# Differential attention: the two maps joined by a product with a diagonal in the turn

**Profiler page.** One profiled execution on the slowest core, in us unless ns is written; L12 is line 12 of the kernel. 1 busy time (PEld: TensorE's weight loads), 2 busy tenths in 40 slices (PEclk: granted clock), 3 DMA queues, 4 the chain that ended last, 5 costly groups with the idle time before them and its releaser, 6 DMA issues. The chain is left out here.

```text
span 1501.9 us, 19767 instructions
## 1 busy us (share of the span) xinstructions
PE 1277.7 (85%) x6081; PEld 697.0 (46%) x6082; DVE 1092.7 (73%) x2494; ACT 868.5 (58%) x1876; POOL 345.9 (23%) x234
## 2 busy tenths in 40 slices
PE   4888888888888877599999958989899999999953
PEld 2344444444544444466999822346224623453332
DVE  5999989998999999541222247653887588757898
ACT  3999989999999999323111106532554156416621
POOL 2212100220022000012000056810771077008500
PEclk8999979997999899769999969999999999999976
DMA  7678843683478342276655450110011001100100
GB/s 224 190 222 228 209 132 128 175 225 107 146 190 210 113 137 89 93 262 207 205 165 184 137 188 2 29 29 14 1 29 29 28 0 28 28 14 1 29 1 28
DMA packets 105728, 167.37 MB, mean 111 GB/s; under 512 B 8872, under 2 KB 63224, under 8 KB 104368
## 3 DMA queue, kind: packets, MB, share of 16 engines
q1 hardware_dynamic: 100352, 158.67, 35.5%
q0 software_dynamic: 1984, 4.72, 1.0%
q10 hardware_dynamic: 3312, 3.02, 0.6%
HBM read 130.74 MB, written 10.47 MB: 94 GB/s over the span
## 5 line engine op out<-in xcount | busy, mean ns | idle before, releaser
L456 ACT ACTIVATE a_prob<-a_prob,a_neg_max 128x512 f32<-128x512 f32 x512 | 368.3, 728 | 19.9 <-DVE a_neg_max L578 19.0
L578 DVE CUSTOM_DVE_ANT_0 a_prob<-a_bank,a_mask 128x512 f32<-128x512 f32 x512 | 332.1, 675 | 2.1 <-PE a_bank L350 2.1
L350 PE MATMUL a_bank<-a_k_packed,a_q_packed 96*128 96x512 bf16 x512 | 189.8, 406 | 85.2 <-DVE a_neg_max L578 68.4
L596 DVE SCALAR_TENSOR_TENSOR a_attn<-a_prob,a_coef 128x512 f32<-128x512 f32 x256 | 198.3, 775 | 16.4 <-PE a_bank L350 12.5
L1736 ACT ACTIVATE c_prob<-c_prob 128x1024 f32<-128x1024 f32 x128 | 135.0, 1056 | 122.2 <-DVE c_prob L1862 121.5
L1862 DVE TENSOR_SCALAR c_prob<-c_scores 128x1024 f32<-128x1024 f32 x128 | 153.5, 1211 | 55.1 <-PE c_scores L1435 53.6
L359 PE MATMUL a_bank<-ident,a_attn 128*128 128x128 f32 x1024 | 167.3, 288 | 7.1 <-ACT a_attnT L464 5.8
L359 PEld LDWEIGHTS a_bank<-ident,a_attn 128*128 128x128 f32 x1024 | 126.6, 147 | 99.4 <-issue 58.0
L1382 POOL TENSOR_TENSOR c_key_sum<-c_key_sum,c_prob 128x1024 f32<-128x1024 f32 x64 | 151.9, 2374 | 8.8 <-POOL c_key_sum L1382 4.0
L1435 PE MATMUL c_scores<-c_qT,kT 64*128 64x512 f32 x512 | 136.7, 644 | 18.1 <-DVE c_prob L1862 13.9
L464 ACT COPY a_attnT<-a_bank 128x512 f32<-128x512 f32 x256 | 148.7, 582 | 5.5 <-PE a_bank L359 5.1
(11 more groups left out here) (287 smaller groups left out, 1783.7 us busy)
## 6 DMA issues: line engine op xcount, KB each, us to landing
a_mask<-in_mask_Bx16xSxS_ff_dram SPq DMA_DIRECT2D x64, 1024.0 KB, 5.4
b_w<-in_L_ffn_W_dram SPq DMA_DIRECT2D x24, 1024.0 KB, 4.9
a_k_packed<-a_part SPq DMA_DIRECT2D x96, 128.0 KB, 5.4
a_q_packed<-a_part SPq DMA_DIRECT2D x96, 128.0 KB, 5.7
b_w_all<-in_L_ffn_W_dram SPq DMA_DIRECT2D x8, 1024.0 KB, 12.5
c_recip_b<-c_recip_d SPq DMA_DIRECT2D x14, 512.0 KB, 5.6
x_sorted<-zeros SPq DMA_DIRECT2D x24, 128.0 KB, 5.5
b_x_slots<-x_sorted SPq DMA_DIRECT2D x24, 128.0 KB, 2.9
```

The lines of the kernel that those rows point to most:

```text
L350: pe.matmul(score_ps[n % 4][:, :], q_packed[:, hm, q * P:(q + 1) * P], k_packed[:, hm, :], start=True, stop=True).then_inc(S["scores"], 1)
L456: act.activation(tile, tile, ACT.Exp, bias=neg_max[:, h % 2, q, m:m + 1], scale=-1.0, accum_out=row_sum[:, h % 2, m, q:q + 1]).then_inc(S[ ...
L578: dve.tensor_tensor_reduce(prob[:, h % 2, q, m, :], score_ps[(u * MAPS + m) % 4][:, :], mask[:, h % 2, q, :], -1.0, 3.0e38, ALU.add, ALU.m ...
L596: dve.scalar_tensor_tensor(out=attn[:, h % 2, q, :], in0=prob[:, h % 2, q, 1, :], scalar=coef[:, h % 2, q:q + 1], in1=prob[:, h % 2, q, 0, ...
```

**Timings so far.**

- median of 3 runs: 1502.83 us (1498.61 to 1502.96)
- the profiled execution: 1503.66 us, span 1501.9 us
- busy over the span: TensorE, VectorE, ScalarE, GpSimd: 1277.7, 1092.7, 868.5, 345.9 us
- busy from 100 to 500 us, four stretches of 100 us: VectorE: 95.60, 95.82, 95.14, 98.03 us
- the same: ScalarE: 94.76, 94.61, 93.09, 95.39 us
- the same: TensorE: 86.21, 86.55, 85.02, 86.91 us
- the same: granted TensorE clock, as a share: 0.94, 0.93, 0.88, 0.97
- TensorE from 100 to 600 us, lines L309, L316, L328 and L377 (projections, output, turn of the output): 25.4 + 25.0, 13.2, 11.6, 27.4 us busy
- GpSimd from 100 to 600 us, L285, one subtraction of 128 x 512: 1157 ns

**Task.**

```python
    def _L0_xattn_ref(query, key, value, attn_mask, W_q, W_k, W_v, W_o, ..., rms_scale):
        B, S, D = (2, 512, 256); H = 16; DH = D // H; SCALE = 1.0 / np.sqrt(DH)
        q1, q2 = (q[..., :DH], q[..., DH:])
        k1, k2 = (k[..., :DH], k[..., DH:])
        lam = jnp.exp(jnp.sum(lambda_q1 * lambda_k1, -1)) - jnp.exp(jnp.sum(lambda_q2 * lambda_k2, -1)) + LAMBDA_INIT
        s1 = jnp.einsum('bhqd,bhkd->bhqk', q1, k1) * SCALE + attn_mask
        s2 = jnp.einsum('bhqd,bhkd->bhqk', q2, k2) * SCALE + attn_mask
        attn = jax.nn.softmax(s1, axis=-1) - lam * jax.nn.softmax(s2, axis=-1)
        out = jnp.einsum('bhqk,bhkd->bhqd', attn, v)
        rms = jnp.sqrt(jnp.mean(out * out, axis=-1, keepdims=True) + EPS)
        out = out / rms * rms_scale * (1.0 - LAMBDA_INIT)
        return out.transpose(0, 2, 1, 3).reshape(b, s, H * DH) @ W_o
...
    x = x + _L0_xattn_ref(_layernorm(x), ctx_1024, ctx_1024, mask, ...)      # 4 batches, 512 tokens
    x = x + _L0_ffn_ref(_layernorm(x), ...)       # 8 experts, the best one of each token
    x = x + _L1_xattn_ref(_layernorm(x), ctx_1024, ...)
    x = x + _L1_ffn_ref(_layernorm(x), ...)
```

**Modification.** VectorE no longer joins the maps. GpSimd makes, for each head, four diagonal matrices of 128 x 128 with the coefficients of the four row tiles (`diagonals`). TensorE turns the first map with the transpose as before and adds, in the same PSUM region, the product of the second map with the diagonal: 16 such float32 matmuls for each head. The copies out of the turn's banks are shared: ScalarE copies the even turns, VectorE the odd ones. `prob` becomes a ring of 11 units in place of two heads' worth, freed by the turns of a whole head; `attn` is gone, the lags are shorter and the projections lie in other units.

```diff
-        prob = sb("prob", [P, 2, TOK_TILES, MAPS, SEQ])
-        raw_w = prob[:, 1, 0:2, :, :]
-        attn = sb("attn", [P, 2, TOK_TILES, SEQ])
+        PROBS = 11
+        prob = sb("prob", [P, PROBS, MAPS, SEQ])
+        raw_w = prob[:, TOK_TILES:TOK_TILES + 2, :, :]
+        diag = sb("diag", [P, 2, TOK_TILES, P])
...
-        COEF, COMBINE, TURN, COPY, VALUES, COPY_VALUES, TURN_OUT, GATHER = 5, 6, 11, 11, 16, 15, 18, 18
-        OUT_SQUARES, OUT_ROOT, OUT_NORM, NEXT_XN = 14, 15, 16, 28
-
-
-
-        PLAN = [(1, "qk", 6, 0), (5, "qk", 7, 0), (12, "v", 0, 0), (14, "v", 1, 0),
+        COEF, TURN, COPY_EVEN, COPY_ODD, VALUES, COPY_VALUES, TURN_OUT, GATHER = 5, 8, 7, 8, 12, 11, 14, 14
...
+        PLAN = [(1, "qk", 6, 0), (8, "v", 0, 0), (10, "v", 1, 0), (13, "qk", 7, 0),
...
+        def prob_of(b, n):
+
+            return (b * UNITS + n) % PROBS
...
+                def diagonals(b, h, w):
+
+                    g = b * HEADS + w // TOK_TILES
+                    pool.wait_ge(S["coef_ready"], g + 1)
+                    if g >= 2:
+                        pool.wait_ge(S["turned"], (g - 1) * TOK_TILES)
+                    pool.tensor_tensor(diag[:, h % 2, :, :], ident[:, :].rearrange("p (a n) -> p a n", a=1).broadcast_to([P, TOK_TILES, P]),
+                                       coef[:, h % 2, :].rearrange("p (q a) -> p q a", a=1).broadcast_to([P, TOK_TILES, P]), ALU.mult
+                                       ).then_inc(S["diag_ready"], 1)
+
                 def body(b, u, first, last, tail):
+                    if (s := stage(u, COEF, first, tail)) and s[1] == 0:
+                        diagonals(b, s[0], s[2])
...
                 def turn(b, h, k, w):
+                    n = b * UNITS + w
                     if k == 0:
-                        pe.wait_ge(S["combined"], (b * HEADS + w // TOK_TILES + 1) * TOK_TILES)
-                    if not (isinstance(b, int) and b == 0 and w < 2):
-
-                        pe.wait_ge(S["attnT_ready"], b * UNITS + w - 1)
+                        pe.wait_ge(S["diag_ready"], n // TOK_TILES + 1)
+                    if n >= 2:
+
+                        pe.wait_ge(S["attnT_odd" if k % 2 else "attnT_even"], n // 2)
                     for q in range(TOK_TILES):
-                        mm = pe.transpose(turn_ps[w % 2][:, q * P:(q + 1) * P], attn[:, h % 2, q, k * P:(k + 1) * P], ident[:, :])
+                        at = prob_of(b, w - k + q)
+                        turned = turn_ps[k % 2][:, q * P:(q + 1) * P]
+                        pe.matmul(turned, prob[:, at, 0, k * P:(k + 1) * P], ident[:, :], start=True, stop=False, is_transpose=True)
+                        mm = pe.matmul(turned, prob[:, at, 1, k * P:(k + 1) * P], diag[:, h % 2, q, :], start=False, stop=True)
                     mm.then_inc(S["turned"], 1)
...
-                    act.copy(attnT[:, place(h, k), :], turn_ps[w % 2][:, :]).then_inc(S["attnT_ready"], 1)
+                    act.copy(attnT[:, place(h, k), :], turn_ps[w % 2][:, :]).then_inc(S["attnT_even"], 1)
...
-                    if (s := stage(u, COPY, first, tail)):
+                    if (s := stage(u, COPY_EVEN, first, tail)) and s[1] % 2 == 0:
...
-                    if not (isinstance(b, int) and b == 0 and u < 2 * TOK_TILES):
-
-                        dve.wait_ge(S["combined"], (b * HEADS + u // TOK_TILES - 2) * TOK_TILES + u % TOK_TILES + 1)
+                    if b * UNITS + u >= PROBS:
+
+                        dve.wait_ge(S["turned"], ((b * UNITS + u - PROBS) // TOK_TILES + 1) * TOK_TILES)
...
-                def combine(b, h, q, w):
-                    if q == 0:
-                        dve.wait_ge(S["coef_ready"], b * HEADS + w // TOK_TILES + 1)
-                    if q == 0 and not (isinstance(b, int) and b == 0 and w < 2 * TOK_TILES):
-
-                        dve.wait_ge(S["turned"], b * UNITS + w - TOK_TILES)
-                    dve.scalar_tensor_tensor(out=attn[:, h % 2, q, :], in0=prob[:, h % 2, q, 1, :], scalar=coef[:, h % 2, q:q + 1],
-                                             in1=prob[:, h % 2, q, 0, :], op0=ALU.mult, op1=ALU.add).then_inc(S["combined"], 1)
+                def copy_turned(b, h, k, w):
+                    n = b * UNITS + w
+                    if k == 3 and n >= TOK_TILES:
+
+                        dve.wait_ge(S["values"], n // TOK_TILES)
+                    dve.wait_ge(S["turned"], n + 1)
+                    dve.tensor_copy(attnT[:, place(h, k), :], turn_ps[k % 2][:, :]).then_inc(S["attnT_odd"], 1)
...
-                    if mixed:
-                        combine(b, *mixed)
...
+                    if moved and moved[1] % 2:
+                        copy_turned(b, *moved)
```

More of the change, by code:

```diff
@@ L137, in diff_attention @@
                  "xn_ready in_turned in_copied qk_mm part1 part2 part3 packed0 packed1 v_mm v_copied "
-                 "scores masked exp combined coef_ready rest_ready turned attnT_ready values value_copied out_turned gathered "
+                 "scores masked exp coef_ready diag_ready rest_ready turned attnT_even attnT_odd values value_copied out_turned gathered "
                  "ms_ready rms_ready on_ready on_turned oT_ready wo_mm x_added dve_own").split()
@@ L146, in diff_attention @@
         BLOCKS = HEADS // 2
-        COEF, COMBINE, TURN, COPY, VALUES, COPY_VALUES, TURN_OUT, GATHER = 5, 6, 11, 11, 16, 15, 18, 18
-        OUT_SQUARES, OUT_ROOT, OUT_NORM, NEXT_XN = 14, 15, 16, 28
-        PLAN = [(1, "qk", 6, 0), (5, "qk", 7, 0), (12, "v", 0, 0), (14, "v", 1, 0),
+        COEF, TURN, COPY_EVEN, COPY_ODD, VALUES, COPY_VALUES, TURN_OUT, GATHER = 5, 8, 7, 8, 12, 11, 14, 14
+        OUT_SQUARES, OUT_ROOT, OUT_NORM, NEXT_XN = 10, 11, 12, 28
+        PLAN = [(1, "qk", 6, 0), (8, "v", 0, 0), (10, "v", 1, 0), (13, "qk", 7, 0),
                 (21, "turn_o", 0, -1), (23, "turn_o", 1, -1), (25, "out", 0, -1), (28, "out", 1, -1),
@@ L158, in diff_attention @@
         START = [("in", 0), ("in", 1), ("in", 2), ("in", 3), ("qk", 0), ("qk", 1)]
-        FIRST_PLAN = [(1, "qk", 2, 0), (5, "qk", 3, 0), (8, "qk", 4, 0), (12, "v", 0, 0), (14, "v", 1, 0),
+        FIRST_PLAN = [(1, "qk", 2, 0), (5, "qk", 3, 0), (8, "v", 0, 0), (10, "v", 1, 0), (13, "qk", 4, 0),
                       (17, "qk", 5, 0), (21, "qk", 6, 0), (25, "qk", 7, 0)] + [p for p in PLAN if p[3] > 0]
@@ L352, in turn @@
                 def turn(b, h, k, w):
+                    n = b * UNITS + w
                     if k == 0:
-                        pe.wait_ge(S["combined"], (b * HEADS + w // TOK_TILES + 1) * TOK_TILES)
-                    if not (isinstance(b, int) and b == 0 and w < 2):
-                        pe.wait_ge(S["attnT_ready"], b * UNITS + w - 1)
+                        pe.wait_ge(S["diag_ready"], n // TOK_TILES + 1)
+                    if n >= 2:
+                        pe.wait_ge(S["attnT_odd" if k % 2 else "attnT_even"], n // 2)
                     for q in range(TOK_TILES):
-                        mm = pe.transpose(turn_ps[w % 2][:, q * P:(q + 1) * P], attn[:, h % 2, q, k * P:(k + 1) * P], ident[:, :])
+                        at = prob_of(b, w - k + q)
+                        turned = turn_ps[k % 2][:, q * P:(q + 1) * P]
+                        pe.matmul(turned, prob[:, at, 0, k * P:(k + 1) * P], ident[:, :], start=True, stop=False, is_transpose=True)
+                        mm = pe.matmul(turned, prob[:, at, 1, k * P:(k + 1) * P], diag[:, h % 2, q, :], start=False, stop=True)
                     mm.then_inc(S["turned"], 1)
                 def values(b, h, w):
-                    pe.wait_ge(S["attnT_ready"], b * UNITS + w + TOK_TILES)
+                    pe.wait_ge(S["attnT_even"], (b * UNITS + w + TOK_TILES) // 2)
+                    pe.wait_ge(S["attnT_odd"], (b * UNITS + w + TOK_TILES) // 2)
                     if h == 0:
@@ L454, in exps @@
                         act.wait_ge(S["masked"], (b * UNITS + u) * MAPS + m + 1)
-                        tile = prob[:, h % 2, q, m, :]
+                        tile = prob[:, prob_of(b, u), m, :]
                         act.activation(tile, tile, ACT.Exp, bias=neg_max[:, h % 2, q, m:m + 1], scale=-1.0,
@@ L569, in ready, with add_mask @@
                         dve.wait_ge(S[f"mask_in{h % 2}"], (b * (HEADS // 2) + h // 2 + 1) * 16)
-                    if not (isinstance(b, int) and b == 0 and u < 2 * TOK_TILES):
-                        dve.wait_ge(S["combined"], (b * HEADS + u // TOK_TILES - 2) * TOK_TILES + u % TOK_TILES + 1)
+                    if b * UNITS + u >= PROBS:
+                        dve.wait_ge(S["turned"], ((b * UNITS + u - PROBS) // TOK_TILES + 1) * TOK_TILES)
                     dve.wait_ge(S["scores"], (b * UNITS + u + 1) * MAPS)
-                def add_mask(u, m):
+                def add_mask(b, u, m):
                     h, q = head(u), u % TOK_TILES
-                    dve.tensor_tensor_reduce(prob[:, h % 2, q, m, :], score_ps[(u * MAPS + m) % 4][:, :], mask[:, h % 2, q, :], -1.0, 3.0e38,
```

(15 more changed lines are left out.)

**Estimate beforehand.** VectorE and ScalarE bound the attention before; TensorE was to become the bound, 64 heads x (10.0 - 8.85) = +74 us, plus some 15 us for waits and clock: 1590 us, range 1545 to 1640.

**Outcome.** Change in run time: +8.8%.

With the change the kernel takes 1634.84 us (median of 4 runs, 1633.01 to 1636.64) against 1502.26 us before: the ratio is 1.0881, with a 95% interval of 1.0864 to 1.0898. That is 132.6 us more, in a direction that was forecast and half as much again as the 88 us forecast.

A forecast was written before the change was run, and what follows sets the result against it.

The forecast's parts named there:

- the 88 us forecast: Whole kernel: 1590 us predicted, in a range of 1545 to 1640; slower by over 0.3% at chance 0.91.
- VectorE and ScalarE together bound the attention before: Attention before the change: VectorE busy 95 to 98%, ScalarE 93 to 95%, 8.85 us a head, TensorE not far behind.
- A product takes 0.23 us, 16 of them 3.7 us a head: TensorE in the attention: each float32 product is two records of 0.115 us, 16 products a head.
- TensorE then needs 10.0 us a head, +74 us: Attention: 6.3 us of other TensorE work plus 3.7 of products, against 8.85 us a head before, over 64 heads.
- Waits on the turn's banks and on the freed ring, and a clock not always full, add 2 to 3%, some 15 us: Attention: an estimated allowance for these waits and a granted clock not always at 1.0, on top of TensorE's work.
- A copy costs VectorE what it costs ScalarE, 581 ns: Copies of the turns: two a head move to VectorE at ScalarE's 581 ns, some 1.2 us a head.
- The steadier stream keeps the clock up: TensorE in the attention: steadier work should keep the granted clock up; no size given.
- If the product hid behind the transpose's weight load, at 0.11 us, the time would end near 1455 us: Strongest case against, TensorE in the attention: 8.1 us a head; faster by over 0.3% had chance 0.06.

**Why the forecast had the direction and mis-sized the waits.**

The main cause, in two parts. TensorE's work grew by the products, until it fills a head on its own: with the values (their product and what follows it) moved one unit later, TensorE is busy 99 to 100 us of 100 and the kernel takes 1573.4 us, 71 us over before. The other 61.4 us, to 1634.8, come of a wait that the new order makes once a head: the values follow the last turn so closely that they wait for a mask and a copy on VectorE, and moving them takes most of that away. In the traces a head became 0.89 us shorter by the move, of which 0.64 us lie in the step from the scores to the values (1.27 to 0.63 us); the waits listed ahead of the scores fell too, from 40.4 to 22.4 us in all, which fits the rest. With only the copy put ahead of the mask, the kernel took 1608.6 us, 26.3 us less.

Point by point, the forecast's steps in short:

- "VectorE and ScalarE together bound the attention before": borne out. With the joins gone, the product left out and the values moved, the kernel takes 1444.6 us, 58 us under before, with ScalarE busy 92 to 95 us of 100 again.
- "A product takes 0.23 us, 16 of them 3.7 us a head": borne out. From start to start it took 0.223 us on average over 655 of them that the next transpose followed, 3.6 us a head. The Trainium skill, page "FP8 and Floating Point Precision", section "TensorE Precision Notes", says that a true float32 product takes four passes through the array. The trace agrees: a bf16 score, one record over 512 columns, takes 0.215 us from start to start (two in 0.43 us), and four passes over 128 columns are as many, so an estimated 0.215 us.
- "TensorE then needs 10.0 us a head, +74 us": borne out with the values moved: 9.87 us a head and +71 us; 6.3 us of other work and 16 products of 0.223 us make 9.87.
- "Waits on the turn's banks and on the freed ring, and a clock not always full, add 2 to 3%, some 15 us": this is the step that failed. With everything that moving the values gave back, the waits were 61 us. The forecast named the ring that the turns set free as a source of waits, but priced it by a share of the time, not by following the order: first a mask, which waits for the turn, then the copy, both while TensorE has only two scores (0.43 us) to do. The order in the code and the durations before the change, 0.61 us from a mask to the next instruction and 581 ns a copy, put 1.2 us in line there. In the trace after, at one head, it was 0.21 us from the start of the scores until the turn had run out, 0.61 us for the mask, 0.69 us for the copy and 0.10 us to the values: 1.61 us, of which the scores' work covers 0.43. That the time came out at 1634.8 us and still within the forecast's 1545 to 1640 us is due to the width of that range.
- "A copy costs VectorE what it costs ScalarE, 581 ns": 686 ns in the trace. VectorE, busy about 66 us of 100, had the time, but one copy a head stands in the line ahead of the values.
- "The steadier stream keeps the clock up": the granted clock was 1.00 in five of six stretches of 100 us, against 0.88 to 0.97 in four before. With the product left out, and TensorE busy 74 to 89 us of 100, it was 0.90 to 1.00. So the clock did rise; that the steadiness of the stream is the reason is not shown.
- "If the product hid behind the transpose's weight load, at 0.11 us, the time would end near 1455 us": the product took twice that. And with the product left out altogether, in the order of the change, the kernel took 1555.0 us (one run), 53 us over before.

| | with the product | without it |
|---|---|---|
| values where the change has them | 1634.8 us | 1555.0 us (one run) |
| values a unit later | 1573.4 us | 1444.6 us |

The two costs don't add: the product costs 80 us in one row and 129 us in the other, though it is 228 us of TensorE's work in both. In the first row the head is held up by a round of waits (values for the copy, the next head's turn behind the values, ScalarE's copy and exponentials behind that turn, VectorE's coefficients, masks and copy behind those), and part of the products hides in it; in the second row, without the product, ScalarE and VectorE set 7.96 us a head, and with it TensorE's 9.87 stand against that. The round itself, and that products hide in it, is inferred from the order of the instructions and the waits in the trace; that it runs through the values is shown, by the 110 us that their move brought with the product left out. VectorE's wait for the exponentials, 134 us in the trace and the longest on that engine, was nearly all slack: with the coefficients and diagonals a unit later the kernel took 1628.0 us, 7 us less. What those 7 us were is left open.

A ring of 12 places, which by the order in the code would free the mask's place without the turn that it now waits for, wasn't tried. That wait alone is not what costs: with the values moved it was still there, 47.3 us from 100 to 640 us, while TensorE was full.

**What to carry to other kernels.**

Work moved from two full engines to a third must be priced at the third's full sum: here TensorE had 6.3 us of work in 8.8 us a head, room for 2.5 of the 3.6 us. A change that also shortens the distance between stages needs a second sum: go through the order on each engine around the closest hand-over and add what stands in line between producer and consumer; one unit more of distance gave back 61 us without touching any work. And the length of a listed wait says little: 134 us of VectorE's waiting for the exponentials were worth 7 us, the 36.5 us listed ahead of the values 61.

**What the hardware showed that was not expected.**

The same copy of 128 x 512 float32 out of PSUM took 686 ns on VectorE and 585 ns on ScalarE. A float32 product of 128 x 128 ran at 0.223 us from start to start in between transposes of 0.114 us each, although the weight load of each of its two records is listed with 194 ns, 388 ns together: the listed times of loads overlap the matmuls and each other (1754 loads of 194 ns are 340 us, in 269.3 us of busy time), and only the step from start to start says what a product costs in a full stream.
